# Column registers for the segment sums: four to a load, a group ahead and unchecked, in place of one checked load per addition

**Profile.** The page is one execution under the profiler, slowest core; times in us unless marked ns, Lnnn a source line. Parts: engine busy times, 40 slices in busy tenths (PEclk is TensorE's granted clock), DMA queues, the critical chain, the costliest instruction groups (busy, mean ns, idle before and its releaser), DMA issues.

```text
span 2299.4 us, 28217 instructions
## 1 busy us (share of the span) xinstructions
PE 2042.2 (89%) x8011; PEld 1365.6 (59%) x8011; DVE 1158.3 (50%) x2376; ACT 592.8 (26%) x1262; POOL 1052.6 (46%) x1049
## 2 busy tenths in 40 slices
PE   7999999979998989999677788888898669999998
PEld 3456446435555555555343466677776668888865
DVE  4999999323343443334466656544454841111232
ACT  2332323311111111111322231212221552222222
POOL 0000000066666666666566666666665124444442
PEclk9999999989999999999898899999999679999999
DMA  7432324345555555555643444333233374444463
GB/s 272 160 126 99 139 113 172 138 156 182 181 170 180 187 177 180 176 180 176 159 126 117 135 139 126 91 88 90 85 89 79 119 281 120 121 120 120 116 179 69
DMA packets 129400, 329.83 MB, mean 143 GB/s; under 512 B 24929, under 2 KB 57729, under 8 KB 127969
## 3 DMA queue, kind: packets, MB, share of 16 engines
q0 software_dynamic: 54672, 134.89, 23.5%
q1 hardware_dynamic: 71280, 191.33, 22.4%
q10 hardware_dynamic: 3296, 1.80, 0.3%
HBM read 199.22 MB, written 128.71 MB: 143 GB/s over the span
## 4 chain that ended last, share of the span: by engine, by line
PE 75%; DVE 9%; issue 6%; another core or an unknown queue 5%; ACT 2%; DVEq 1%; DMA 1%; POOL 0%; ACTq 0%; POOLq 0%
PE bank L576 26%; PE bank L637 14%; PE bank L1832 8%; PE bank L1800 6%; PE bank L1730 4%; PE bank L1721 4%; PE bank L512 3%; PE bank L1811 2%; DVE arena L651 2%; PE bank L1633 1%; DVE arena L363 1%; DVEq L647 1%; PE bank L1698 1%; PE bank L1612 1%
## 5 line engine op out<-in xcount | busy, mean ns | idle before, releaser
L576 PE MATMUL bank<-arena,work 128*128 128x512 f32 x1600 | 751.2, 603 | 38.1 <-ACT arena L569 19.8
L651 DVE TENSOR_TENSOR arena<-arena,bank 128x257 f32 x880 | 371.0, 422 | 659.7 <-PE bank L637 304.3
L637 PE MATMUL bank<-arena 128*128 128x257 f32 x1760 | 501.8, 396 | 88.1 <-DVE arena L651 49.3
L617 POOL DMA_INDIRECT arena<-table_bwd,arena x440 | 432.4, 983 | 244.2 <-PE bank L637 109.3
L617 POOL DMA_INDIRECT arena<-table_fwd,arena x440 | 425.1, 966 | 216.5 <-issue 103.2
L576 PEld LDWEIGHTS bank<-arena,work 128*128 128x128 f32 x1600 | 298.5, 192 | 310.0 <-issue 283.6
L637 PEld LDWEIGHTS bank<-arena 128*128 128x128 f32 x1760 | 327.5, 196 | 250.9 <-issue 214.7
L569 ACT ACTIVATE arena<-bank 128x512 f32<-128x512 f32 x400 | 236.2, 598 | 814.6 <-PE bank L576 528.3
L1832 PE MATMUL bank<-arena 128*128 x896 | 199.2, 379 | 0.7 <-ACT arena L1554 0.7
L853 POOL MEMSET arena<- 128x6425 f32 x1 | 5.5, 5453 | 423.3 <-PE bank L532 423.3
L891 POOL DMA_INDIRECT out<-xn,work x56 | 89.7, 1601 | 219.8 <-DVE xn L192 154.5
(11 more groups left out here) (322 smaller groups left out, 1760.1 us busy)
## 6 DMA issues: line engine op xcount, KB each, us to landing
table_fwd<-arena SPq DMA_DIRECT2D x100, 512.0 KB
table_bwd<-arena SPq DMA_DIRECT2D x100, 512.0 KB
arena<-in_W SPq DMA_DIRECT2D x35, 1024.0 KB
arena<-in_W SPq DMA_DIRECT2D x2, 4096.0 KB, 14.0
arena<-table_fwd,arena POOLq DMA_INDIRECT x440
arena<-table_bwd,arena POOLq DMA_INDIRECT x440
mix_rows<-arena SPq DMA_DIRECT2D x25, 256.0 KB
arena<-mix_rows SPq DMA_DIRECT2D x50, 128.0 KB
```

The source lines that it names most:

```text
L576: last = pe.matmul(ps[4 + s % 2][:, :], xT[t % 2][:, k * P:(k + 1) * P], ar(W_off[d] + k * 4096 + c * 512, 512), start=(k == 0), stop=(k = ...
L617: e.indirect_dma_start(msg[b][:, 0:C], None, table[d], bass.IndirectOffsetOnAxis(ap=idx[d][:, n % TE:n % TE + 1], axis=0)).then_inc(s_ga[b ...
L637: pe.matmul(ps[SEG[n % len(SEG)]][:, 0:W], oh[b], msg[b], start=True, stop=True).then_inc(s_sm, 1)
L651: vec.tensor_tensor(to, to, ps[SEG[n % len(SEG)]][:, 0:W], ALU.add).then_inc(s_ac, 1)
```

**Old kernel.**

| | us |
|---|---|
| median of 3 runs | 2127.31 |
| lowest to highest | 2122.15 to 2127.33 |
| profiled execution, span from first to last instruction | 2299.4 |
| TensorE busy with matmuls in it | 2042.2 (89%) |
| VectorE busy in it | 1158.3 (50%) |
| ScalarE busy in it | 592.8 (26%) |
| GpSimd busy in it | 1052.6 (46%) |

**Task.**

```
proj = jnp.einsum('ni,rio->rno', feat, W)
m = proj[etypes, src_idx] + bias
m = m * norm_per_edge[:, None]
return segment_sum(m, dst_idx, num_segments=n)
...
x = x + gnn(xn) + mixer(xn)
x = x + expert_ffn(layernorm(x))
```

**Patch.** Four consecutive columns are loaded into four registers of VectorE by one call, after the second addition of the group before; the first four are loaded before the first addition. The call is told to leave out the range check, since the values were clamped where they were computed. The additions, their waits and the one-hot matrices stay as they were.

```diff
@@ -640,15 +640,28 @@
             for n in range(lo, hi):
                 sum_tile(e, n)
 
+        column = {}
+
+        def load_columns(n):
+
+            t = n % TE
+            _, at = nc.values_load_multi_w_load_instructions(
+                gmapi[n // TE][0:1, t:t + 4], engines=(vec.engine,), min_val=0, max_val=(NT - 1) * W,
+                skip_runtime_bounds_check_because="edge_places clamps the tile to NT - 1 before it multiplies by W")
+            column.update((n + i, v) for i, v in enumerate(at))
+
         def add_sums(e, lo, hi):
 
             for n in range(lo, hi):
-                d, t = n // TE, n % TE
-                at = e.value_load(gmapi[d][0:1, t:t + 1], min_val=0, max_val=(NT - 1) * W)
+                d = n // TE
+                if n == 0:
+                    load_columns(0)
                 e.wait_ge(s_sm, n + 1)
                 V.wait(s_ac, n)
-                to = acc[d][:, ds(at, W)]
+                to = acc[d][:, ds(column.pop(n), W)]
                 vec.tensor_tensor(to, to, ps[SEG[n % len(SEG)]][:, 0:W], ALU.add).then_inc(s_ac, 1)
+                if n % 4 == 1 and n + 3 < 2 * TE:
+                    load_columns(n + 3)
                 if n % 4 == 3 and n + RING - 3 < 2 * TE:
                     onehots(n + RING - 3)
 
```

**Outcome.** The edit saved 0.74% of the run time.

The changed kernel takes 2110.32 us (median of 4 runs, 2108.13 to 2111.42) beside 2126.44 us for the kernel before in the same runs: a ratio of 0.9926, 95% interval 0.9913 to 0.994. About 16 us are gone, 0.7%, which is clear of the noise. The profiled execution of it took 2111.31 us, with a span of 2109.5 us, so its rows can be read as times. The profile of the kernel before that stands ahead of the prediction had a span of 2299.4 us, far above its timed runs, and is not used for differences; the kernel before was profiled once more, with a span of 2120.2 us.

The account below looks back on a forecast made before the run. VectorE only follows TensorE, so only TensorE's waits for additions, 85 us, count; 40% closer spacing saves 34 us, less a third given back, about 23 us. Forecast 2,104 us, between 2,082 and 2,124.

Parts of the forecast that it names:

- the spacing: Between ready additions at L651 on VectorE: forecast to fall from 0.83 us to about 0.5 us, about 40%.
- the wait: TensorE waiting for additions: 49.3 us by name and at most 35.9 us put down to issue before L637, 85 us in all.
- the share given back: A third of the 34 us saving, taken off because TensorE meets its next wait earlier, leaving about 23 us.
- Ready additions start 0.83 us apart because of what stands in the queue between them: VectorE at L651: about 0.4 us idle between 0.42 us additions was put down to column load, check and address arithmetic.
- The check goes wholly and three loads of four go too, so about 0.5 us: VectorE's queue between additions: removing the check and three loads of four was to bring a ready group from 0.83 to 0.5 us.
- What counts is the time in which TensorE waits for an addition, at most 85 us: TensorE before L637: only its waits for additions matter, 85 us in all, of which 34 us was to go.
- A third is given back, since TensorE then meets the gathers: TensorE meets its next wait earlier, at the projection's copies or the gathers, cutting the 34 us saving to about 23 us.
- The load of four registers holds the queue longer than the checks it replaces: Strongest opposing case, between second and third addition: each group's backlog ends later, about 2,140 us; chance of slower 0.08.

**Why the prediction was right, and what it had wrong.**

Forecast were about 23 us less, 2,104 us in a range of 2,082 to 2,124 us; measured were 16 us less, 2110.32 us. The mechanism was right. The three sizes that the sum was made of (the spacing, the wait, the share given back) were not, and that the sum came near is partly luck.

**The cause.** The 16 us (2126.44 to 2110.32 us, ratio 0.9926, 0.9913 to 0.994) come from the range check alone. With the check left out and still one load for each addition the kernel took 2106.13 us against 2125.56 us (ratio 0.9915, 0.9901 to 0.9929), the whole gain; with one load of four columns but the checks kept, all four in one place of the queue, it took 2125.55 us (ratio 1.0007, 0.9997 to 1.0018), none of it. With the check gone, loading four columns at once gives nothing that can be told from one load each (ratios 0.9926 and 0.9915, whose intervals overlap).

**"Ready additions start 0.83 us apart because of what stands in the queue between them": right.** While an addition of 0.42 us ran, VectorE's queue did a load of 0.30 us, a comparison of 0.19 us and an assertion of 0.02 us, 0.58 us with the gaps between them, before it could wait for the next product. For the addition at 835.45 us of the kernel before, profiled again, the trace has the end of the assertion 0.18 us after the end of the addition. Without the check the load is done before the running addition ends (0.09 us before it, for the addition at 838.66 us of the kernel with the check alone left out), and ready additions stand 0.63 us apart.

**"The check goes wholly and three loads of four go too, so about 0.5 us": the wrong term.** The spacing fell by 0.20 us where 0.33 us was forecast, and those 0.20 us are the part of the check that outlasted the addition, 0.18 us in the trace. The three loads of four were credited with the rest and are worth nothing: a load already ran beside the addition, as it does with a single load for each addition and no check, also 0.63 us apart. The other 0.21 us between additions are idle time behind the end of the one before, which the change leaves; a kernel with fixed columns and no registers came down to 0.53 us and was not quicker for it (ratio 0.9941, 0.9926 to 0.9957). The Trainium skill, DMA: Bandwidth & Descriptors, section "Latency and other measured facts", gives `tensor_load` a floor of about 600 ns and says that the compiler unrolls it fourfold by default to spread that cost. Here the load that the profile calls TENSOR_LOAD took 0.30 us, half as much, and spreading it was worth nothing, since it was hidden already.

**"What counts is the time in which TensorE waits for an addition, at most 85 us": right in kind, too large.** The profile that it was read from was a long one (a span of 2299.4 us). In a profile of 2120.2 us the wait is 49.5 us by name, with none put down to issue before the product. The change took 28.2 us of it (to 21.3 us), 57% where 40% was forecast, so that the two errors nearly cancel: 28 us where 34 were forecast. That is luck: with the check alone left out, at the same spacing of 0.63 us, the wait fell by 17.0 us only (to 32.5 us), in a kernel no slower. The spacing alone does not say how much of a named wait goes.

**"A third is given back, since TensorE then meets the gathers": right, and it is more.** Of the 28.2 us, 20.7 came back as waits for gathered tiles (from 5.1 to 25.8 us). While TensorE computes the k and q rows, its wait for additions fell from 38.6 to 12.2 us and its wait for gathers rose to 14.7 us. In the kernel before, profiled again, this stage reads (TensorE's waits):

```profile
engine line waited for: us in total, times, longest us
PE bank L637 <- DVE arena L651: 38.6, 49, 8.6
```

and in the changed kernel:

```profile
PE bank L637 <- DMA arena<-table_bwd,arena: 14.7, 25, 2.5
PE bank L637 <- DVE arena L662: 12.2, 13, 3.6
```

In the first the additions are the only wait, so a quicker addition shortens the stage (163.1 to 149.7 us). In the second TensorE waits longer for gathers than for additions, and the next microsecond off an addition mostly turns into a wait for GpSimd: with fixed columns and no load the waits for additions fell to 11.9 us in all, those for gathers rose to 32.4 us, and the median was no shorter (2112.61 us). In the last stage before the final addition GpSimd works without a break in both kernels (no wait of it is longer than 0.3 us): 228 gathers 1.28 us apart in the kernel before and 231, 1.29 us apart, in the changed one, which needs 303.6 us for the stage against 299.0 us. TensorE is nearly full there too, busy for 290.7 and 292.3 us.

**Where the 16 us lie.** Over the backward pass the 440 gathers take 581.1 us in the kernel before and 565.8 us in the changed one, 15 us less. GpSimd needs 0.98 us for one and 0.30 us before the next, 1.28 us, which is about 563 us for 440 (an estimate): the kernel before lay 18 us above the gathers' own pace, the changed one 3 us, so little more was to be gained on this path. The two profiles themselves are only 10.7 us apart, of which the named waits before the product explain 7.5 us (28.2 less 20.7). In the profile of the changed kernel the backward gathers begin 5 us later, at 1027.2 against 1022.3 us; GpSimd stands for 11.8 us before the first of them, and the last write of their table lands 0.9 us before it (a piece of the chain of work: start, us, what):

```profile
1015.77 10.54 DMA table_bwd<-arena
```

With the check alone left out they begin at 1023.5 us. And the profiled execution of the kernel before was a quick one, 2121.93 us where the median is 2126.44 us. Whether other runs of the changed kernel begin late as well, no run shows; so the medians rest on the timed runs, and the profiles show where the gain lies rather than all of its size. The forward pass gained nothing, since TensorE was busy throughout.

**"The load of four registers holds the queue longer than the checks it replaces": it does not happen.** The load of four takes 0.34 us against 0.30 us for one, less than the 0.42 us of the addition beside it. With the four checks behind it the queue was held: the next addition started 1.71 us after the one before it.

**What to carry to other kernels.**

Work in an engine's queue costs time only where it outlasts the instruction that runs beside it: take the queue's load, comparison and assertion from the start of the first to the end of the last, gaps included (0.58 us here; the three alone add up to 0.51 us), compare that with the busy time of the instruction (0.42 us), and expect about the excess back (0.20 us came back). Where values were already clamped on the chip, leaving out the range check is the first thing to try; grouping the loads by four gave nothing here. Before crediting the whole wait to the change, look at the producer behind it: here the gathers, at best 1.28 us apart, stood just behind, and waits for them took the place of most of the waits for additions that went.

**What the runs showed of the hardware beyond that.**

A load of four neighbouring registers took 342 to 344 ns where a load of one took 302 to 305 ns, so three more registers cost about 40 ns. The four checks behind a grouped load were not spread over the group: they all stood at one place of the queue and held one addition by 1.29 us, and that grouping alone left the time where it was.
